# Unread identity products in TensorE's waits at both ends of a 32-graph kernel, and a weight wait split in two

### What is the reference?

```python
h = relu(layernorm(x))
for l in range(2):                                  # graph layers
    m_left, m_right = h @ W_left[l].T, h @ W_right[l].T
    u_left, u_right = h @ m_left.T / sqrt(384), h @ m_right.T / sqrt(384)
    u = u_left * triu(adj) + u_right * triu(adj, 1).T
    e = exp(u) * adj
    ctx = (e / (e.sum(2) + 1e-10)) @ (h @ W_lin[l].T + b_lin[l])
    h = relu(layernorm_ddof1(ctx) * ln_a[l] + ln_b[l])
x = x + h
h = relu(layernorm(x))
q, k, v = h @ Wq.T, h @ Wk.T, h @ Wv.T + bv         # 12 heads of 32
p = softmax(q @ k.T * 384 ** -0.5 + 2 * adj)        # per head; an all-zero row gives 0
return x + (p @ v) @ Wo.T + bo
```

### Which lines change?

Two tables name positions in `TENSOR_FIRST` and `TENSOR_LAST`; each entry gives a bank and a count. Ahead of the tile at such a position, TensorE waits until that bank's last tile has been read out and then issues that many products of the 128x128 identity with itself into the bank. Nobody reads them; the bank's next tile starts its sum afresh. The first table adds 95 such products at 8 positions, the last 72 at 13. The loop has none.

In the first graph, G's first tile waited for two split weights (left and right) ahead of all its products; now the left half waits for the first and the right half for the second. The diff also names the loop's end (of the same value) and gives GpSimd a branch for a kind of step that no table holds.

```diff
+WARM_FIRST = {
+    0: (0, 10), 2: (0, 36), 9: (0, 19), 11: (1, 10), 13: (1, 4), 22: (1, 5), 34: (4, 3), 62: (3, 8),
+}
+WARM_LAST = {
+    22: (0, 5), 57: (4, 5), 60: (4, 7), 64: (4, 7), 68: (2, 7), 74: (4, 4), 81: (6, 2), 85: (6, 4), 88: (5, 8),
+    91: (4, 7), 98: (4, 10), 102: (4, 3), 111: (0, 3),
+}
...
-    for g, *step in TENSOR_FIRST:
+    for i, (g, *step) in enumerate(TENSOR_FIRST):
         bank = BANK[tuple(step)]
-        first.append(last.get(bank))
+        first.append((last.get(bank), last.get(WARM_FIRST.get(i, (None, 0))[0])))
         last[bank] = g, tuple(step)
...
+            def keep_busy(warm, before):
+                bank, count = warm
+                wait_for_bank(before)
+                for _ in range(count):
+                    pe.matmul(banks[bank][:, 0:P], ident[:, :], ident[:, :], start=True, stop=True)
...
                 elif kind == "G":
                     _, l, c = step
                     if c == 0:
-                        if first:
-                            pe.wait_ge(weight_lo, 3 * l + 2)
                         pe.wait_ge(gnn_free[l].sem, gnn_free[l].at(g, tile_index("T", NB)))
                     for i, side in enumerate(("left", "right")):
+                        if first and c == 0:
+                            pe.wait_ge(weight_lo, 3 * l + 1 + i)
                         ins = product(tile[:, i * NODES:(i + 1) * NODES],
...
-            for before, (g, *step) in zip(first_before, TENSOR_FIRST):
+            for i, ((before, free), (g, *step)) in enumerate(zip(first_before, TENSOR_FIRST)):
+                if i in WARM_FIRST:
+                    keep_busy(WARM_FIRST[i], free)
                 run(g, tuple(step), before)
...
-            for before, (back, *step) in zip(last_before, TENSOR_LAST):
+            for i, ((before, free), (back, *step)) in enumerate(zip(last_before, TENSOR_LAST)):
+                if i in WARM_LAST:
+                    keep_busy(WARM_LAST[i], free)
                 run(GRAPHS - back, tuple(step), before)
```

More of the change, by code:

```diff
@@ L258 @@
 }
-LOOP_BEGIN = 4
+LOOP_BEGIN, LOOP_END = 4, GRAPHS - 0
 def tenants():
     last, first, loop, end = {}, [], [], []
-    for g, *step in TENSOR_FIRST:
+    for i, (g, *step) in enumerate(TENSOR_FIRST):
         bank = BANK[tuple(step)]
-        first.append(last.get(bank))
+        first.append((last.get(bank), last.get(WARM_FIRST.get(i, (None, 0))[0])))
         last[bank] = g, tuple(step)
-    for n in range(LOOP_BEGIN, GRAPHS):
+    for n in range(LOOP_BEGIN, LOOP_END):
         before = []
@@ L278, in tenants @@
     assert all(before == loop[0] for before in loop)
-    for back, *step in TENSOR_LAST:
+    for i, (back, *step) in enumerate(TENSOR_LAST):
         bank = BANK[tuple(step)]
-        end.append(last[bank])
+        end.append((last[bank], last.get(WARM_LAST.get(i, (None, 0))[0])))
         last[bank] = GRAPHS - back, tuple(step)
@@ L531, in _ @@
                 run(g, tuple(step))
-            with sp.Fori(LOOP_BEGIN, GRAPHS) as n:
+            with sp.Fori(LOOP_BEGIN, LOOP_END) as n:
                 for behind, *step in SYNC_ORDER:
@@ L605, in run @@
                         .then_inc(z_std[l].sem, 1)
+                elif kind == "SC":
+                    k = step[1]
+                    pool.wait_ge(scale_ready.sem, scale_ready.at(g, k + 1))
+                    for i in range(2):
+                        col = 2 * k + i
+                        ins = pool.tensor_scalar(prob[:, k % PROB_BUFS, i, :], prob[:, k % PROB_BUFS, i, :],
+                                                 row_scale[:, col:col + 1], None, ALU.mult)
+                    ins.then_inc(prob_ready.sem, 1)
             pool.memset(power[:, 0, :], 0.5).then_inc(consts, 1)
@@ L615, in _ @@
                 run(g, tuple(step))
-            with pool.Fori(LOOP_BEGIN, GRAPHS) as n:
+            with pool.Fori(LOOP_BEGIN, LOOP_END) as n:
                 for behind, *step in GPSIMD_ORDER:
@@ L718, in _ @@
                 run(g, tuple(step))
-            with act.Fori(LOOP_BEGIN, GRAPHS) as n:
+            with act.Fori(LOOP_BEGIN, LOOP_END) as n:
                 for behind, *step in SCALAR_ORDER:
@@ L915, in _ @@
                 run(g, tuple(step))
-            with dve.Fori(LOOP_BEGIN, GRAPHS) as n:
+            with dve.Fori(LOOP_BEGIN, LOOP_END) as n:
                 for behind, *step in VECTOR_ORDER:
@@ L1071, in _ @@
             first_before, loop_before, last_before = tenants()
-            for before, (g, *step) in zip(first_before, TENSOR_FIRST):
+            for i, ((before, free), (g, *step)) in enumerate(zip(first_before, TENSOR_FIRST)):
+                if i in WARM_FIRST:
+                    keep_busy(WARM_FIRST[i], free)
                 run(g, tuple(step), before)
-            with pe.Fori(LOOP_BEGIN, GRAPHS) as n:
+            with pe.Fori(LOOP_BEGIN, LOOP_END) as n:
                 for (behind_before, tile), (behind, *step) in zip(loop_before, TENSOR_ORDER):
                     run(n - behind, tuple(step), (n - behind_before, tile))
-            for before, (back, *step) in zip(last_before, TENSOR_LAST):
+            for i, ((before, free), (back, *step)) in enumerate(zip(last_before, TENSOR_LAST)):
+                if i in WARM_LAST:
+                    keep_busy(WARM_LAST[i], free)
                 run(GRAPHS - back, tuple(step), before)
```

### Where does the old version spend its time?

The page is one execution under the profiler, slowest core; times in us unless marked ns, Lnnn a source line. Parts: engine busy times, 40 slices in busy tenths (PEclk is TensorE's granted clock), DMA queues, the critical chain, the costliest instruction groups (busy, mean ns, idle before and its releaser), DMA issues.

```text
span 1872.8 us, 47507 instructions
## 1 busy us (share of the span) xinstructions
PE 1811.7 (97%) x13824; PEld 1717.1 (92%) x13824; DVE 1612.5 (86%) x5290; ACT 1324.1 (71%) x3755; POOL 556.5 (30%) x841
## 2 busy tenths in 40 slices
PE   4999999999999999999999999999999999999976
PEld 4889999999999999999999999999999999999964
DVE  5778889998889998888898888999888999888865
ACT  3276777776777777777777777787677777776676
POOL 2322223332222332322332222333222233232210
PEclk8999999999999999999999999999999999999987
DMA  5247655547756556756555765555774655675543
GB/s 208 36 67 119 93 82 89 91 83 109 109 77 83 87 91 99 109 85 88 80 91 93 109 96 77 86 91 86 109 108 73 86 89 89 102 109 83 70 73 57
DMA packets 146003, 171.51 MB, mean 92 GB/s; under 512 B 9392, under 2 KB 132272, under 8 KB 145840
## 3 DMA queue, kind: packets, MB, share of 16 engines
q1 hardware_dynamic: 145968, 171.09, 58.0%
HBM read 57.80 MB, written 12.58 MB: 38 GB/s over the span
## 4 chain that ended last, share of the span: by engine, by line
PE 92%; DVE 3%; ACT 2%; DMA 1%; issue 1%; POOL 0%; SPq 0%; DVEq 0%; ACTq 0%
PE ps_bank L928 63%; PE ps_bank L1049 9%; PE ps_bank L1006 7%; PE ps_bank L1061 5%; PE ps_bank L1039 5%; PE ps_bank L964 2%; PE ps_bank L1013 1%; ACT prob L685 1%; DMA prob_t<-in_w 1%; ACT prob L694 0%; DVE neg_t L877 0%; DMA qk_stack<-qk_parts 0%; ACT prob_t L705 0%; DVE att L830 0%; POOL att L588 0%
## 5 line engine op out<-in xcount | busy, mean ns | idle before, releaser
L694 ACT ACTIVATE prob<-prob,row_scale 128x256 f32<-128x256 f32 x768 | 343.7, 503 | 153.0 <-DVE row_scale L898 152.9
L685 ACT ACTIVATE prob<-neg_t,neg_max 128x256 f32<-128x256 f32 x768 | 382.7, 502 | 68.2 <-PE ps_bank L1049 40.3
L877 DVE CUSTOM_DVE_ANT_0 neg_t<-ps_bank,adj_c 128x256 f32<-128x256 f32 x768 | 292.4, 418 | 80.3 <-PE ps_bank L1039 66.3
L705 ACT ACTIVATE prob_t<-ps_bank 128x512 f32<-128x512 f32 x384 | 224.9, 596 | 92.5 <-PE ps_bank L1049 84.0
L885 DVE TENSOR_REDUCE any_t<-neg_t 128x2 f32<-128x512 f32 x384 | 258.4, 674 | 0.1
L1049 PE MATMUL ps_bank<-ident,prob 128*128 128x128 f32 x1536 | 221.4, 277 | 13.1 <-ACT prob_t L705 4.7
L1049 PEld LDWEIGHTS ps_bank<-ident,prob 128*128 128x128 f32 x1536 | 182.5, 143 | 23.8 <-ACT prob_t L705 6.5
L645 ACT ACTIVATE g_hi<-ps_bank 128x512 fp32r<-128x512 f32 x192 | 114.1, 594 | 103.9 <-PE ps_bank L928 103.9
L581 POOL TENSOR_TENSOR acc<-x,vecs 128x384 f32<-128x384 f32 x64 | 63.7, 1017 | 395.5 <-DMA out<-acc 395.5
L928 PE MATMUL ps_bank<-hT_hi,w_hi_left 128*128 128x256 f32 x576 | 169.4, 294 | 10.9 <-DVE hT_lo L739 10.9
L598 POOL TENSOR_TENSOR h_lin_lo<-h_lin,h_lin_hi 128x384 fp32r<-128x384 f32 x128 | 121.3, 948 | 160.9 <-ACT h_lin_hi L658 160.9
(11 more groups left out here) (124 smaller groups left out, 5689.3 us busy)
## 6 DMA issues: line engine op xcount, KB each, us to landing
qk_stack<-qk_parts SPq DMA_DIRECT2D x384, 256.0 KB, 6.3
x_in<-in_x SPq DMA_DIRECT2D x32, 384.0 KB, 7.6
x<-in_x SPq DMA_DIRECT2D x32, 384.0 KB, 3.7
out<-acc SPq DMA_DIRECT2D x32, 384.0 KB, 6.0
adj_tr<-in_adj_t SPq DMA_DIRECT2D x32, 256.0 KB, 6.5
adj_n<-in_adj SPq DMA_DIRECT2D x32, 256.0 KB, 8.3
adj_c<-in_adj SPq DMA_DIRECT2D x32, 256.0 KB, 8.2
weight_room<-in_w SPq DMA_DIRECT2D x4, 576.0 KB, 4.0
```

The source lines that it names most:

```text
L685: ins = act.activation(prob[:, k % PROB_BUFS, i, :], neg_t[:, k % 2, i, :], ACT.Exp, bias=neg_max[:, col:col + 1], scale=-1.0, accum_out=r ...
L694: ins = act.activation(prob[:, k % PROB_BUFS, i, :], prob[:, k % PROB_BUFS, i, :], ACT.Copy, scale=row_scale[:, col:col + 1])
L705: act.activation(prob_t[:, :, 2 * pr:2 * pr + 2, qb * P:(qb + 1) * P], banks[BANK[step]][:, :].rearrange("p (a b m) -> p a b m", a=NB, b=2 ...
L877: ins = dve.tensor_tensor_reduce(neg_t[:, k % 2, i, :], banks[BANK[step]][:, i * NODES:(i + 1) * NODES], adj_c[:, qb, :], -2.0, BIG, ALU.a ...
```

### How fast was the old version?

| | us |
|---|---|
| median of 3 runs | 1874.28 (1873.05 to 1874.49) |
| the profiled execution's own time | 1874.49 |
| its span | 1872.8 |
| TensorE busy | 1811.7 (97%) |
| VectorE busy | 1612.5 (86%) |
| ScalarE busy | 1324.1 (71%) |
| GpSimd busy | 556.5 (30%) |

### Faster or slower?

The edit saved 0.52% of the run time.

The changed kernel takes 1863.66 us (median of 5 runs, 1863.41 to 1864.89), against 1874.28 before (5 runs in the same session, 1873.05 to 1876.02): 10.6 us less by the medians. The ratio on record is 0.9948, 95% interval 0.9935 to 0.9962, that is 7.1 to 12.2 us. The profiled execution took 1864.89 us, its span is 1863.2 against 1872.8 before, so the two profiles differ by 9.6 us.

The account below looks back on a forecast made before the run. The prediction took TensorE to bound the kernel between its ends; gains of 6 us at the start and 3 and 2 at the end sum to 11, so 1863 us, 8 times in 10 within 1857 to 1871.

Parts of the forecast that it names:

- TensorE sets the pace between the ends: From 300 to 900 us TensorE is busy throughout at a granted clock of 1.00; the change touches only the ends.
- The start is worth 8.5 us at most, of which 6 count: First graph's products and transposes at half clock would give back 8.5 us at full clock, 6 of them counted.
- Layer 0's G: At the start, some 24 products at half clock would give back about 2.5 us at full clock.
- X: At the start, layer 0's twelve X products at half clock would give back about 2 us at full clock.
- the transposes: At the start, six transposes at half clock would give back about 1 us at full clock.
- Layer 1's G: At the start, some 28 products at half clock would give back about 3 us at full clock.
- The discount for VectorE and the transfers: They also pace the following graphs, so only 6 of the start's 8.5 us were counted.
- The end is worth 5 us: At the end, QK products give 2 us, neighbouring ones 1, the last eighteen and the tiles just ahead 2.
- the forecast's even chance: Last products 2.4 us and tiles ahead 1.5, if the clock holds through the ScalarE stretch; counted as 2.
- From 1850 to 1860 us ScalarE sets the pace: Near the end ScalarE is busy 9.57 of 10 us, so full clock gives nothing there.
- The split weight wait gives nothing: At the first G, the 8.11 us wait ends with VectorE's read-out of T, so splitting the weight wait gains nothing.
- Products too dear for their waits: Thirty-six identity products at 0.45 us take 16 us in an 8.11 us wait; kernel about 1885 us; slower: chance 0.07.

### Why was the forecast right, and where its terms were off?

The outcome, 1863.66 us, was forecast at 1863, and the direction and mechanism were right. Two of its terms were mis-sized in opposite directions: the start gave 7.2 us instead of 6, the end 2.4 to 3.3 instead of 5. That the sum, 11 us, is so near the 10.6 measured by the medians (9.6 between the profiles) is partly luck.

The main cause of the gain is TensorE's granted clock at the kernel's start. VectorE runs the same 5290 instructions in the same order in every version, so how much earlier one of them starts than in the kernel before, its lead, tells what has been gained up to it. From 34 to 50 us the clock was 0.54 before and is 1.00 now, and the lead is 5.3 us by 55 us and 7.2 by 123, kept through the whole loop. With the fills of the start alone the kernel took 1866.6 us, 6.9 less than before in the same session. With the three fills ahead of layer 0's X (the first graph's attention times values), layer 1's T (its transposes) and layer 1's G (its weight products) taken out again, the clock from 34 to 50 us was 0.50, the products ran as slowly as before, and 3.6 us of the lead were lost by 55 us. That run's span was 5.6 us longer; the rest was lost later, nearly all of it at full clock. The Trainium skill, "TensorE: Matmul & The Clock Gate", section "What's actually happening", says that the array's clock is gated to half rate according to how busy TensorE has recently been; the traces of the start agree: 0.54 and 0.50 with the waits open, 1.00 with them filled.

**TensorE sets the pace between the ends, so what the start gains is kept.** Right: 7.19 us at 123 us, 7.13 at 1795.

**The start is worth 8.5 us at most, of which 6 count.** Mis-sized, low: it was 7.2. Layer 0's G was put at 2.5 us. From its beginning to that of the U products behind it (the scores) it took 9.93 us instead of 11.83, but it began 0.93 later, behind a fill that lasted until 17.83 us, and U began only 1.0 earlier. X was put at 2 and the transposes at 1; from U's start to the start of layer 1's G the gain grew by 1.6. Layer 1's G was put at 3 and gave 2.8. That is 5.4 of 8.5. What the forecast lacked is the second graph: there was another fall of the clock, to 0.93 on average from 100 to 120 us before and 1.00 now, and the gain grew from 5.4 us at 57 us to 5.6 at 111 and 7.2 at 123. The fill there accounts for it: with that fill kept and three others taken out, the lead grew by the same 1.6 us, and with no fill at the start it didn't grow. The discount for VectorE and the transfers was misplaced: the gain grew in that stretch instead of shrinking.

**The end is worth 5 us: 3 at the QK products and around them, 2 at the last ones.** Mis-sized, high: 2.4 between the two profiles, 3.3 by the medians when the end was filled alone. The QK products did get full clock, as forecast: 2.32 us instead of 4.20. The step that failed is that the identity products' own time on the path was put at nothing. In the changed kernel's profile the clock was half just ahead of QK (0.57 from 1796 to 1800 us), and the seven identity products there lasted 2.99 us on the chain of work that ended last, longer than the 1.92 us wait that they fill, so 1.0 us of the 1.9 remained. In a run that differs from the changed kernel only by six products at the start, the clock held there, the seven took 1.56 us and the stretch gave 1.6 us more; 1.0 and 1.6 make 2.6, near the 3 that were forecast. That the fill is what gives QK its clock is not shown: with the start's fills alone the QK products ran at full clock too, in 2.38 us, and that stretch gained 1.2 us without any fill.

At the last products the forecast's even chance that the clock would hold was right to keep. The changed kernel gained 1.5 us from the last attention tiles on, with the clock at 0.66 from 1850 to 1860 us, and with the end's fills alone, at 1.00, 3.7. The two other profiles with these fills gained 1.5 each there, and the one with the start's fills alone 0.1. Over the whole end, the four profiles with its fills gained 2.4, 2.9, 4.0 and 5.2 us, and the one without them 1.5. So the fills help at the end on the whole (by the medians 3.3 us, interval 1.1 to 4.7), but the same end code differs by up to 2.7 us between profiles, with where the clock happens to fall.

**From 1850 to 1860 us ScalarE sets the pace and full clock gives nothing.** Right, and for all of the stretch between QK and the last tiles: in the changed kernel the lead was 8.1 us at 1806 and at 1846 us, though 38 of the last table's 72 products lie there. Its chain there is two transfers of qk_stack of 8.2 and 8.6 us and ScalarE's softmax. With the end's fills alone, at a clock of 1.00, the lead grew by 0.5.

**The split weight wait gives nothing.** Right: with the single wait put back the lead at 123 us was 7.0 instead of 7.2 us, and the first G was released by VectorE's read-out of T.

**Products too dear for their waits would make it slower.** Partly so. The forecast's worst case put an identity product at 0.45 us, and that is its price at half clock: 20 records took 4.63 us, 0.46 a product of two records. At full clock 38 records took 4.40, 0.23 a product, about 1.7 times the 0.14 of a transpose of its shape. So the 36 products ahead of the first G lasted 9.55 us and not 16, against a wait of 8.11, and 8.20 in the run with the start's fills alone, where the transposes ahead of them already ran at full clock (0.94 us instead of 1.54). At full clock the end's fills fit their waits; at half clock they overrun, by about 1 us ahead of QK (2.99 against a wait of 1.92) and 0.5 ahead of the last products (1.58 against 1.04).

The median moved by 10.6 us and the two profiles by 9.6; the profiled execution of the changed kernel was the slowest of its five.

### What carries over to other kernels?

Where the trace shows the tensor engine's own products running at half clock behind waits for other engines, and those products lie on the path, unread products in the waits can give the difference back, as 7.2 us of the start did; price each stretch by its rows at either clock, and count nothing where transfers or another engine set the pace. Size a fill for the wait at full clock, since the same fill costs twice as much when it meets half clock (0.46 us a product against 0.23 here), and count that cost where the fill stands on the path. A fill may also be too short: in the one run with six products fewer ahead of the first G, the clock was half just as G began. Gains in a serial start were kept whole by a loop that the same engine bounds: 7.2 us at 123 us, 7.1 at 1795. A short end needs more than one profile before a gain there is credited to the change.

### What was not expected of the hardware?

A float32 product of two 128x128 tiles shows as two matmul records and costs 0.23 us at full clock; a float32 transpose of such a tile by the same identity is one record, and six took 0.82 us.

The end's instructions, the same in the same order, met half clock at 1796 us in one run and full clock in another (0.57 and 1.00 in the same window), right behind waits of only 0.83 and 0.93 us in both. The last eighteen products took 3.39 and 4.29 us in two kernels with the same fills there, and 5.53 without fills. For a short end stretch one profile is one draw; the start came out within 0.2 us in the two runs that share its fills.
